# Second query weights centred on TensorE, two-operation scaling on GpSimd, split fp16 router and bias, and new orders, in an eight-core transformer kernel

**Profile.** The page is one execution under the profiler, slowest core; times in us unless marked ns, Lnnn a source line. Parts: engine busy times, 40 slices in busy tenths (PEclk is TensorE's granted clock), DMA queues, the critical chain, the costliest instruction groups (busy, mean ns, idle before and its releaser), DMA issues.

```text
span 85.0 us, 1533 instructions; the slowest of 8 cores (82.0 to 85.0 us)
## 1 busy us (share of the span) xinstructions
PE 69.3 (81%) x526; PEld 40.3 (47%) x526; DVE 58.7 (69%) x178; ACT 45.1 (53%) x106; POOL 37.2 (44%) x45
## 2 busy tenths in 40 slices
PE   5968997996879899788899738659774999999930
PEld 2415755673557632254595624446332644644400
DVE  0506329999997793899994899726808556897860
ACT  0005434999999999989978389921212022201000
POOL 0021100000293398952279999999999600000000
PEclk9999999999999999999999999999999569999999
DMA  1979939999970000000000000000000000000101
GB/s 44 222 208 285 293 93 420 297 347 344 394 278 23 0 12 0 0 0 0 0 0 0 8 0 0 0 0 0 0 8 0 0 0 0 0 0 4 62 0 62
DMA packets 2477, 7.23 MB, mean 85 GB/s; under 512 B 668, under 2 KB 1316, under 8 KB 1830
## 3 DMA queue, kind: packets, MB, share of 16 engines
q1 hardware_dynamic: 2470, 7.14, 26.5%
HBM read 6.88 MB, written 0.26 MB: 84 GB/s over the span
## 4 chain that ended last, share of the span: by engine, by line
PE 30%; POOL 22%; ACT 18%; DVE 13%; DMA 6%; issue 6%; SPq 0%; DVEq 0%; ACTq 0%
PE bank L539 14%; POOL ew_low L1243 9%; POOL ew L1237 9%; DMA first<-pack_a 6%; ACT w_t L710 4%; ACT a0t_probs L683 4%; PE bank L546 3%; PE bank L375 3%; DVE a0t_row_max L912 3%; POOL v_blocks L1266 2%; DVE a0t_probsT L925 2%; ACT w_r L703 2%; PE bank L511 2%; ACT f_hid L737 2%; ACT a0t_probsT L648 2%
## 5 line engine op out<-in xcount | busy, mean ns | idle before, releaser
L546 PE MATMUL bank<-warm 128*64 128x512 bf16 x46 | 15.1, 436 | 0.9 <-DVE minus_half L1095 0.9
L1251 POOL TENSOR_SCALAR w_r<-w,w_inv 128x512 f32<-128x512 f32 x8 | 5.5, 702 | 16.8 <-DVE w_deq L954 14.0
L1237 POOL TENSOR_SCALAR ew<-ew 128x512 f32<-128x512 f32 x8 | 12.0, 1500 | 1.4 <-ACT ew_high L648 0.9
L1243 POOL TENSOR_TENSOR ew_low<-ew,ew_high 128x512 f16<-128x512 f32 x8 | 9.0, 1156 | 0.2
L416 PE MATMUL bank<-first,a0t_probs 128*128 128x128 f32 x40 | 5.9, 278 | 2.8 <-ACT a0t_probs L683 2.5
L546 PEld LDWEIGHTS bank<-warm 128*64 128x64 bf16 x46 | 4.6, 121 | 6.5 <-issue 4.3
L1086 DVE SCALAR_TENSOR_TENSOR e_acc<-bank,e_mix_w,e_acc 128x256 f32<-128x256 f32 x14 | 6.5, 482 | 1.7 <-PE bank L539 0.8
L925 DVE SCALAR_TENSOR_TENSOR a0t_probsT<-bank,a0t_probsT 128x512 f16<-128x512 f32 (+1 forms) x12 | 6.7, 597 | 0.6 <-ACT a0t_probsT L648 0.4
L416 PEld LDWEIGHTS bank<-first,a0t_probs 128*128 128x128 f32 x40 | 4.2, 140 | 5.0 <-issue 4.6
L648 ACT ACTIVATE a0t_probsT<-bank 128x512 f16<-128x512 f32 (+1 forms) x12 | 5.7, 519 | 0.3
L430 PE MATMUL bank<-v_blocks,a0t_probsT 128*128 128x51 f16 x120 | 4.4, 186 | 1.6 <-POOL v_blocks L1266 1.1
(11 more groups left out here) (169 smaller groups left out, 152.9 us busy)
## 6 DMA issues: line engine op xcount, KB each, us to landing
w<-w SPq DMA_DIRECT2D x2, 1024.0 KB, 9.9
ew<-experts SPq DMA_DIRECT2D x2, 1024.0 KB, 15.2
layer_sb<-layer SPq DMA_DIRECT2D x1, 1024.0 KB, 13.9
first<-pack_a SPq DMA_DIRECT2D x1, 424.0 KB, 5.5
x_in<-x SPq DMA_DIRECT2D x2, 128.0 KB, 3.8
wq_sb<-wq SPq DMA_DIRECT2D x1, 256.0 KB, 5.8
wv_sb<-wv SPq DMA_DIRECT2D x1, 256.0 KB, 5.8
wo_sb<-wo SPq DMA_DIRECT2D x1, 256.0 KB, 9.3
```

Of the source, the lines that this page charges most:

```text
L546: pe.matmul(bank[0:64, :], warm[:, :], warm[:, :].unsqueeze(1).to_broadcast([P, HALF // 64, 64]), start=True, stop=True)
L1237: G.tensor_scalar(pair, pair, WSCALE, None, ALU.mult).then_inc(s_ew_scaled, 1)
L1243: G.tensor_tensor(ew_low[:, c, 2 * g:2 * g + 2, :].rearrange("p e n -> p (e n)"), ew[:, c, 2 * g:2 * g + 2, :].rearrange("p e n -> p (e n) ...
```

**Starting point.**

- three timed runs: 85.48, 87.53 and 88.06 us, median 87.53 us
- profiled execution: time: 86.91 us
- its span, slowest core (core 3): 85.0 us
- spans of the eight cores: 82.0 to 85.0 us, granted clock 0.973 to 1.000
- busy: PE: 69.3 us (81%)
- busy: DVE: 58.7 us (69%)
- busy: ACT: 45.1 us (53%)
- busy: POOL: 37.2 us (44%)
- chain that ended last: PE 30%, POOL 22%, ACT 18%, DVE 13%, DMA 6%, issue 6%

**Reference program.**

```python
x = x + tanh(g_xattn[0]) * attention0(layernorm(x), ctx)        # 16 heads of 16
x = x + tanh(g_ffn[0])   * bitlinear_ffn(layernorm(x))          # 256 -> 1024 -> 256
x = x + tanh(g_xattn[1]) * attention1(layernorm(x), ctx)
x = x + tanh(g_ffn[1])   * top1_experts(layernorm(x))           # 8 experts, 256 -> 256

def bitlinear(x, w, b):            # activations to 255 levels, weights to -1, 0, 1
    return einsum(act_quant(rmsnorm(x)), weight_quant(w)) + b
# ffn: bitlinear(gelu(bitlinear(x, w1, b1)), w2, b2)

logits = x @ router_w.T + router_b
top1, weight = argmax(softmax(logits)), max(softmax(logits))
out = (x @ expert_w[top1].T + expert_b[top1]) * weight
```

**Change tried.** Second attention: instead of centring its rows on VectorE, PE multiplies the query weights of layer 1 by the centring matrix (I - 1/D), ScalarE copies the product, and the query turns the uncentred rows. On GpSimd the scalings get a second operation, `+ 0.0`. The first half of the hidden bias is added by VectorE from a broadcast copy, the second by a PE row product. GpSimd rounds the second half of the hidden layer. The router multiplies fp16 halves (scaled by 1024), the expert bias likewise. The last pair of tile 1 is two separate experts in two banks. The constants come by ScalarE's queue, apart from keys and context. All five engine lists are reordered, and `keep_warm` counts change.

```diff
@@ transfers @@
-            sp.dma_start(first[:, :], pack_a).then_inc(s_first, 16)
+            sp.dma_start(first[:, CTX:PACK_A], pack_a[:, CTX:PACK_A]).then_inc(s_keys_in, 16)
+            sp.dma_start(wq0_sb[:, :, :].rearrange("p c n -> p (c n)"), wq0).then_inc(s_wq0, 16)
             sp.dma_start(x_in[1][:, :], x[P:S, :]).then_inc(s_x[1], 16)
-            sp.dma_start(wq0_sb[:, :, :].rearrange("p c n -> p (c n)"), wq0).then_inc(s_wq0, 16)
...
+            nc.scalar.dma_start(first[:, 0:CTX], pack_a[:, 0:CTX]).then_inc(s_consts, 16)
@@ PE @@
             def query_turn(a):
-                pe.wait_ge(a.s_stats, a.nth(3, 4))
-                turn(a.centred, a.banks[0], a.s_xT_psum)
+                pe.wait_ge(s_consts, 16)
+                if a.layer == 0:
+                    pe.wait_ge(a.s_stats, 3)
+                    turn(a.centred, a.banks[0], a.s_xT_psum)
+                else:
+                    pe.wait_ge(FF[a.t].s_x_out, 1)
+                    turn(a.x_in, a.banks[0], a.s_xT_psum)
+
+            def centre_query(dst):
+
+                pe.wait_ge(s_centre, 2)
+                pe.wait_ge(s_layer1, 16)
+                for c in range(C):
+                    for k in range(C):
+                        mm = pe.matmul(dst[:, c * D:(c + 1) * D], centre[:, (c + k) % 2, :], wq1_sb[:, k, :],
+                                       start=(k == 0), stop=(k == C - 1))
+                mm.then_inc(s_wq1_psum, 1)
...
             def router(e):
-                pe.wait_ge(s_small, SMALL)
-                pe.matmul(e.banks[1][:, 0:E], ones[0:1, :], rb_sb[:, :], start=True, stop=False)
+                pe.wait_ge(s_router_low, 3)
+                for part in range(2):
+                    pe.matmul(e.banks[1][:, 0:E], ones_row[:, :], rb_parts[:, part, :], start=(part == 0), stop=False)
                 pe.wait_ge(e.s_xT, 1)
+                for part in range(2):
+                    for c in range(C):
+                        pe.matmul(e.banks[1][:, 0:E], e.xT_high[:, c, :], rw_parts[:, part, c, :], start=False, stop=False)
+                pe.wait_ge(e.s_low, 1)
                 for c in range(C):
-                    mm = pe.matmul(e.banks[1][:, 0:E], e.xT[:, c, :], rw_sb[:, c, :], start=False, stop=(c == C - 1))
+                    mm = pe.matmul(e.banks[1][:, 0:E], e.xT_low[:, c, :], rw_parts[:, 0, c, :], start=False, stop=(c == C - 1))
...
             def bias(e):
                 pe.wait_ge(e.s_mixT, 1)
-                pe.wait_ge(s_small, SMALL)
-                pe.matmul(e.banks[1][:, 0:D], e.mixT[:, :], eb_sb[:, :], start=True, stop=True).then_inc(e.s_bias_psum, 1)
+                pe.wait_ge(s_eb_low, 1)
+                pe.matmul(e.banks[1][:, 0:D], e.mixT[:, :], eb_high[:, :], start=True, stop=False)
+                pe.matmul(e.banks[1][:, 0:D], e.mixT[0:E, :], eb_low[:, :], start=False, stop=True).then_inc(e.s_bias_psum, 1)
...
+            def last_pair(e):
...
+                for i, dst in enumerate((e.pair_bank(3), EX[0].pair_bank(2))):
+                    if i == 1:
+                        pe.wait_ge(EX[0].s_acc, 6)
+                    for n, (xs, ws) in enumerate(((e.xT_high, ew_high), (e.xT_high, ew_low), (e.xT_low, ew_high))):
+                        for c in range(C):
+                            mm = pe.matmul(dst[:, 0:D], xs[:, c, :], ws[:, c, 6 + i, :],
+                                           start=(n == 0 and c == 0), stop=(n == 2 and c == C - 1))
+                    mm.then_inc(e.s_pair, 1)
@@ ACT, list of the feed-forward and of the experts @@
             ternary(1, 1)
-            key_copy()
-            expert_high(0)
-            ternary(1, 2)
-            ternary(1, 3)
             gelu(FF[0], 0)
+            gelu(FF[0], 1)
...
+            ternary(1, 2)
+            router_high()
             gelu(FF[1], 0)
+            ternary(1, 3)
...
-            expert_high(7)
             expert_turned(EX[0])
             router(EX[0])
             expert_turned(EX[1])
+            expert_high(5)
+            expert_high(6)
+            expert_high(7)
+            router(EX[1])
@@ DVE @@
+            def hidden(f):
+                dve.wait_ge(s_small, SMALL)
+                dve.wait_ge(f.s_undo, 1)
+                dve.wait_ge(f.s_h_psum, 1)
+                V.scalar_tensor_tensor(f.hid[:, 0:HALF], f.banks[1][:, :], f.undo[:, 0:1], b1_sb[:, :],
+                                       ALU.mult, ALU.add).then_inc(f.s_hid, 1)
@@ POOL @@
-                G.tensor_scalar(pair, pair, WSCALE, None, ALU.mult).then_inc(s_ew_scaled, 1)
+                G.tensor_scalar(pair, pair, WSCALE, 0.0, ALU.mult, ALU.add).then_inc(s_ew_scaled, 1)
...
+            def hidden_round(f):
+
+                pool.wait_ge(f.s_hscale, 5)
+                G.tensor_scalar(f.hm[:, HALF:F], f.hid[:, HALF:F], f.hstep_inv[:, 0:1], MAGIC, ALU.mult,
+                                ALU.add).then_inc(f.s_hm_pool, 1)
...
+            hidden_round(FF[1])
+            value_blocks(0)
             root(FF[1].hnorm, FF[1].hsum, FF[1].s_hsum, 1, FF[1].s_norm)
+            expert_scale(0)
             expert_scale(1)
+            value_blocks(1)
             expert_scale(2)
             expert_scale(3)
-            expert_scale(4)
-            root(A1[0].rstd, A1[0].var_eps, A1[0].s_stats, A1[0].nth(4, 4), A1[0].s_rstd)
+            root(A1[0].rstd, A1[0].var_eps, A1[0].s_stats, 7, A1[0].s_rstd)
             expert_low(0)
             expert_low(1)
-            root(A1[1].rstd, A1[1].var_eps, A1[1].s_stats, A1[1].nth(4, 4), A1[1].s_rstd)
-            value_blocks(0)
+            expert_low(2)
+            root(A1[1].rstd, A1[1].var_eps, A1[1].s_stats, 7, A1[1].s_rstd)
+            expert_low(3)
+            expert_scale(4)
+            expert_low(4)
+            root(EX[0].rstd, EX[0].var_eps, EX[0].s_stats, 3, EX[0].s_rstd)
+            root(EX[1].rstd, EX[1].var_eps, EX[1].s_stats, 3, EX[1].s_rstd)
             expert_scale(5)
-            value_blocks(1)
+            expert_low(5)
             expert_scale(6)
-            expert_low(2)
-            expert_low(3)
-            expert_low(4)
-            expert_low(5)
             expert_low(6)
-            root(EX[0].rstd, EX[0].var_eps, EX[0].s_stats, 3, EX[0].s_rstd)
             expert_scale(7)
             expert_low(7)
-            root(EX[1].rstd, EX[1].var_eps, EX[1].s_stats, 3, EX[1].s_rstd)
```

More of the change, by code:

```diff
@@ L67, in __init__ @@
         self.rstd = sb(n + "rstd", [P, 1])
-        self.centred = sb(n + "centred", [P, D])
+        if layer == 0:
+            self.centred = sb(n + "centred", [P, D])
         self.xT = sb(n + "xT", [P, C, P])
@@ L290, in flamingo_kernel @@
         s_pick = sem("pick_ready")
-        s_v_nat = [sem(f"v_psum{n}") for n in range(2)]
-        s_v_high = [sem(f"v_high{n}") for n in range(2)]
-        s_v_low = [sem(f"v_low{n}") for n in range(2)]
+        s_v_nat = sem("v_psum")
+        s_v_high = sem("v_high")
+        s_v_low = sem("v_low")
         s_abs = [sem(f"abs_summed{n + 1}") for n in range(2)]
@@ L327, in _ @@
             sp.dma_start(layer1_sb[:, :, :, :].rearrange("p w c n -> p (w c n)"), layer1).then_inc(s_layer1, 16)
-            for half in range(2):
-                sp.dma_start(b1_rows[half * STRIPE:half * STRIPE + 1, :],
-                             b1[half * HALF:(half + 1) * HALF].rearrange("(a f) -> a f", a=1)).then_inc(s_small, 16)
+            sp.dma_start(b1_sb[:, :], b1[0:HALF].partition_broadcast(P)).then_inc(s_small, 16)
+            sp.dma_start(b1_row[:, :], b1[HALF:F].rearrange("(a f) -> a f", a=1)).then_inc(s_small, 16)
             sp.dma_start(b2_sb[:, :], b2.partition_broadcast(P)).then_inc(s_small, 16)
@@ L338, in _ @@
                 sp.wait_ge(EX[t].s_acc, E + 1)
-                sp.dma_start(out[t * P:(t + 1) * P, :], EX[t].acc[0][:, :]).then_inc(EX[t].s_out, 16)
-            for t in range(T):
-                sp.wait_ge(EX[t].s_out, 16)
+                sp.dma_start(out[t * P:(t + 1) * P, :], EX[t].acc[0][:, :]).then_inc(s_out, 16)
+            sp.wait_ge(s_out, T * 16)
         @block.tensor
@@ L467, in undo_turn @@
                 pe.wait_ge(f.s_undo, 2)
-                pe.transpose(f.banks[2][0:STRIPE + 1, 0:P], f.undo[:, 1:2].to_broadcast([P, STRIPE + 1]),
+                pe.transpose(f.banks[2][0:1, 0:P], f.undo[:, 1:2],
                              ident).then_inc(f.s_xmT_psum, 1)
             def hidden(f):
-                pe.wait_ge(f.s_xqT, 2)
+                pe.wait_ge(f.s_xqT, 1)
                 pe.wait_ge(s_tern[0], PIECES)
                 for half in range(2):
+                    if half == 1:
+                        pe.wait_ge(f.s_xqT, 2)
                     for k in range(C):
-                        pe.matmul(f.banks[1 + half][:, :], f.xqT[:, k, :], w1t[:, k, half * HALF:(half + 1) * HALF],
-                                  start=(k == 0), stop=False)
-                pe.wait_ge(s_small, SMALL)
[L479 to L482, removed]
```

(48 more changed lines are left out.)

293 lines of the change are left out of this document (177 added, 116 removed).

**After the run.** The kernel now needs 8.3% less time.

| | before | after |
|---|---|---|
| median of the timed runs | 87.01 us (85.48 to 88.06, four runs) | 79.16 us (78.67 to 79.61, four runs) |
| ratio | | 0.917, 95% interval 0.909 to 0.925 |
| span of the slowest core | 85.0 us | 76.6 us |
| spans of all cores | 82.0 to 85.0 us | 75.1 to 76.6 us |
| busy PE, DVE, ACT, POOL | 69.3, 58.7, 45.1, 37.2 us | 65.0, 60.0, 45.8, 31.9 us |

The kernel is faster by 8%. The kernel before was timed anew beside the experiments and came out slower than in this table: 86.74 to 88.99 us, median 88.35, beside the first four, and 86.66 to 88.83 us, median 88.48, beside the last two.

The account below looks back on a forecast made before the run. Where the change acts, no single engine was taken as the bound; second attention and step into the experts wait for GpSimd. 2.5 + 1 + 1 + 0.7 + 1 + 0.8 - 0.5 = 6.5 us off 87.5: 81.0 us, range 78.0 to 84.2.

Parts of the forecast that it names:

- The main cause: Second attention and step into the experts: two-operation scalings on GpSimd take 702 instead of 1500 ns, shortening waits; 2.5 us.
- The order of GpSimd's list: GpSimd ahead of the second attention: value blocks now also come ahead of the scalings; counted within the 2.5 us.
- The clock: Experts' tail: TensorE's clock was 0.66 in 65 to 70 us; a shorter wait saves most of 1 us.
- Centring on TensorE: Second attention: the query's turn no longer waits for the statistics, extra TensorE work sits beside the hidden layer; 1 us.
- Start: First transfers: constants leave the 5.5 us transfer of 424 KB, query weights come ahead of the second rows; 1 us.
- Feed-forward: Feed-forward: earlier first activation and GpSimd rounding one half save 0.8 us, less 0.5 us for added copies on ScalarE.
- half-precision router and bias: Experts' tail: the router's 0.61 us and the bias's 0.69 us become half-precision products; 0.7 us counted.
- the split pair: Experts' tail: the last pair of tile 1 as two separate experts; counted as nothing.
- The way to the other side: Experts: late high halves 5 to 7 stall TensorE, its clock falls, start gains lost: 88.5 us; slower given 0.03.

Follow-up runs that it names:

- the first four: Kernel before with two-operation scalings, 82.86 us; with GpSimd's list reordered, 85.30; with ten added TensorE products, 87.37; changed kernel with one-operation scalings, 83.51.
- the last two: Changed kernel with the second attention centred on VectorE again, 81.77 us; changed kernel with the first transfers of the kernel before, 83.01 us.

**Why the prediction was right.**

**The main cause, and the term for it.** The prediction said that GpSimd's list held up the second attention and the step into the experts, and that a scaling with a multiply and an add would take 702 instead of 1500 ns; it counted 2.5 us. This is the main cause, measured by itself: with `+ 0.0` in the eight scalings as the only edit, the kernel before went to 82.86 us, a ratio of 0.939 (0.931 to 0.948) to the kernel before timed beside it, and its slowest core gained 3.9 us of the 8.1 us of the whole change; the changed kernel with that one edit taken back took 83.51 us instead of 79.16. Both ways it is about half of the gain. The scaling fell to 621 ns. The stretch from the second attention's first row maximum to the experts' normalization fell from 16.91 to 13.82 us, 3.09 us. The term was small by 0.6 us. The term held two waits, 1.09 us for the value blocks and 1.5 us for the experts' root, and was rounded down, and it left out the third, about 0.4 us: the activation began 1.31 us after the shift of the scores before and 0.88 us after it now.

**The order of GpSimd's list.** It was said that value blocks moving ahead of the scalings helps as well. With the list of the kernel before reordered and the scaling left at 1500 ns, that stretch also took 13.82 us, but the experts 18.6 us instead of 17.0: TensorE then waited for the last low halves (1.00 us in one wait), and the first normalization took 1.23 us instead of 0.80 beside GpSimd's work. The kernel took 85.30 us, a ratio of 0.962. Order and short scaling are two ways to the same 3.1 us; the short one costs 0.2 us ahead of the scores, the order alone 1.6 us in the experts.

**The clock.** The prediction counted most of 1 us for the low clock after the wait. In the kernel before, the experts took 18.65 to 18.67 us on the three cores whose TensorE was granted 0.66 (between its levels of 1.2 and 2.4 GHz) in 65 to 70 us, and 16.99 to 17.01 on the five others: 1.64 us, and one of the three was the slowest core. TensorE had been idle for 1.5 us before. With the short scaling as the only edit the wait was gone, no core was low there, and the experts took 16.99 or 17.00 us on all eight. So the term was right in kind and small by 0.6 us. That one of the three low cores was the slowest is partly luck: seven of eight cores were low somewhere, and four of them lost nothing by it. In the profiled execution of the changed kernel none was low before its work ended, but in its three other timed executions the core with the longest span had a mean clock of 0.971 or 0.972. With ten more products without a use in the kernel before, ahead of the turn into the experts, 65 to 70 us stayed at 1.00 and the kernel took 87.37 us (0.983, interval 0.970 to 0.997), but six cores had a lowered clock in another stretch, and no gain of 2% is shown. The Trainium skill (TensorE: Matmul & The Clock Gate, "HAM oscillation — how this bites in real kernels") says that TensorE falls to the lower clock when a wait between its matmuls is long. The traces agree where a wait was long (with the scalings back at 1500 ns in the changed kernel, 4.26 us idle, then 0.50 to 0.68 in the next 5 us on all eight cores). They don't explain why some cores of the kernel before fell and others with the same gaps did not, nor why some fell in 35 to 45 us, where its records show it busy over 70% of the time, in four of the experiments; that stays open.

**Centring on TensorE.** Counted as 1 us; from the second tile's feed-forward output to the scores it took 2.00 instead of 3.16 us. Putting the centring back on VectorE cost 2.35 us (81.77 instead of 79.16 us in all), because the statistics also hold up the second tile's output product, through the turn ahead of it in TensorE's list and through VectorE's copy behind them. In the new orders the move was worth more than the term.

**Start.** Counted as 1 us, all of it for the smaller first transfer and the earlier query weights; 1.24 us on the slowest cores. The size was right and the reason only in part. On the slowest cores the first turn began at 6.37 instead of 6.72 us, 0.35 us, and that is what the transfers gave directly. From there to the first row maximum it took 4.65 instead of 5.54 us, and this part comes from the new lists: with the old first transfers put back into the changed kernel it still took 4.33 to 4.37 us on the four cores whose clock stayed up. The new lists do need the new transfers. Without them the changed kernel took 83.01 us; the first row maximum came 1.2 us later on four cores and over 4 us later on the other four, where the clock fell after TensorE had waited 1.99 to 2.72 us.

**Feed-forward and tail.** The feed-forward was counted as 0.3 us net and gave 0.34. It was a difference of two terms, 0.8 us for an earlier activation and a shared rounding less 0.5 us for added copies, and only the difference is measured. The half-precision router and bias were counted as 0.7 us and the split pair as nothing; without the clock the experts went from 17.01 to 16.37 us, 0.64. The number fits by luck: 0.39 us of it stand before the turn into the experts, which begins 0.47 us after the normalization's start instead of 0.86, since the normalization takes 0.41 us with GpSimd idle instead of 0.80 us beside a scaling. That leaves 0.25 us for the router, the bias, the split pair and the order of the tail together, and none of these was tried by itself.

**The way to the other side** was that the late high halves 5 to 7 would stall TensorE in the experts. The last low half was ready at 68.93 us and wanted at 69.81, so it did not come about; with scalings of 1500 ns in the new orders the experts took 16.84 instead of 16.37 us.

**The sum.** 6.5 us off 87.5 were forecast, 81.0 us with a range of 78.0 to 84.2; the time is 79.16 us, 7.85 below the 87.01 of four runs of the kernel before. The stages of the slowest core give 8.11 us: 3.09 for GpSimd (2.5 counted), 2.28 for clock and tail (1.7), 1.24 for the start (1), 1.16 for the centring (1), 0.34 for the feed-forward (0.3). The direction, the main cause and the size of each stage were right, all but the tail somewhat low. For the start and the tail the reasons given explain less than half of what was gained.

**What to carry to other kernels.**

Compare the mean time of the same shape across an engine's groups: the difference of 702 and 1500 ns for one 128x512 tensor-scalar operation on the same engine is seen in the groups of the page and in no list of waits. Look at what an engine off the critical path has in its queue ahead of the one tiny result that others wait for; shorten or move that, and check when the moved work is wanted. Where cores differ, cut each core's time at the same marks: what is equal on all is the program, what differs is clock and start. Then look into a stage that gained what was forecast, too: in the start and the tail here most of it came from elsewhere.

**What the runs showed of the hardware.**

- A tensor-scalar operation on GpSimd with one operation took 1500 ns for 128x512 fp32 values, with a second one (adding 0.0) 621 ns. The Trainium skill (GPSIMD Engine Reference, "Elementwise — side-by-side cycle accounting") gives 769 ns measured for 512 elements in its best case; the two-operation form beat it here, the one-operation form took twice as long.
- VectorE's operations took longer beside some of GpSimd's. The experts' first normalization (128x256) took 0.41 us on all eight cores of the changed kernel, with GpSimd idle; 0.80 or 0.81 us on all eight of the kernel before, where a scaling began 0.05 us after it; and 1.23 us on all eight with GpSimd's list reordered, where a subtraction was already running. It is no matter of overlap alone: centring the second tile took 0.35 us beside a scaling of 1500 ns and 0.73 or 0.74 us beside the short one. Why is not shown.
- A fall of TensorE's clock hid completely where another engine set the pace: four cores of the kernel before were at 0.66 in 50 to 60 us and lost nothing (16.88 to 16.93 us on all cores). With the short scaling the same fall cost the one core that had it in 50 to 55 us 0.6 us (14.39 instead of 13.80 us).
- The first matmuls set a floor for the start, and it differs between cores: in the changed kernel the twelve `keep_warm` products took 4.12 us on the quickest core and 5.33 on the slowest, and on every core the first turn began right behind them. The slow ones began 0.43 us apart, later ones 0.21, though the profile's clock reads 1.00 for the whole stretch.
